# Score maxima of later attention groups: one reduction per query tile over both key halves

## The edit

A unit of the maxima of groups 1 to 3 is now one query tile of one head against both halves of the keys: two matmuls into a pair of neighbouring banks, and one reduction over both. There are 16 units per group in place of 32, and the four banks are a ring of two pairs. Group 0's spare units, one more in every even position up to 10, become one more pair in positions 0, 4 and 8. Two units (four matmuls) are still filled early, but none is read before the first query addition. The start phase (group 0's own maxima, with separate parts for the two halves) is as before. The turned maxima use the first bank of a pair.

```diff
-        UNITS = HG * QT * 2
+        UNITS = HG * QT
         def unit(u):
-            j, rest = divmod(u, 2 * QT)
-            return j, rest // 2, rest % 2
+            return divmod(u, QT)
+        A_PAIRS = A_RING // PAIR
...
-                at_once = 3 - p % 2 if g == 0 and p < 12 else 2
+                at_once = 1 + (g == 0 and p < 12 and p % 4 == 0)
...
-        EARLY, EARLY_READ = 4, 1
+        EARLY, EARLY_READ = 2, 0
...
         def a_bank(n):
-            return ring_ps[:, n % A_RING, :]
+            return ring_ps[:, n % A_PAIRS * PAIR:(n % A_PAIRS + 1) * PAIR, :]
...
                 dve.wait_ge(a_filled, n + 1)
-                j, q, h = unit(u)
-                dve.tensor_reduce(neg_max_part[:, h, q, j:j + 1], a_bank(n), AX.X, ALU.max,
+                j, q = unit(u)
+                dve.tensor_reduce(neg_max_part[:, 0, q, j:j + 1], a_bank(n), AX.XY, ALU.max,
                                   negate=True).then_inc(a_drained, 1)
...
-                    dve.tensor_tensor(out, neg_max_part[:, 0], neg_max_part[:, 1], ALU.min).then_inc(max_joined, 1)
+                    dve.tensor_tensor(out, neg_max_part[:, 0], neg_max_part[:, 1 if t == 0 else 0], ALU.min).then_inc(max_joined, 1)
...
             def maximum(t, u):
-                wait(pe, a_drained, n - A_RING + 1)
+                wait(pe, a_drained, n - A_PAIRS + 1)
...
-                pe.matmul(a_bank(n), query[t % 2][:, q * P:(q + 1) * P], keys[t % len(keys)][h][:, j, :],
-                          start=True, stop=True).then_inc(a_filled, 1)
+                for h in range(2):
+                    ins = pe.matmul(a_bank(n)[:, h, :], query[t % 2][:, q * P:(q + 1) * P], keys[t % len(keys)][h][:, j, :],
+                                    start=True, stop=True)
+                ins.then_inc(a_filled, 1)
             def turn_max(t):
-                wait(pe, a_drained, n - A_RING + 1)
+                wait(pe, a_drained, n - A_PAIRS + 1)
...
-                u = ("max", 1, PAIRS_OF_MAX - 2 + n // 2)
+                u = ("max", 1, PAIRS_OF_MAX - 2 + n)
```

More of the change, by code:

```diff
@@ L1373, in _ @@
                             dve.wait_ge(a_filled, n + 1)
-                            queries_with_max(t, a_bank(n), a_drained)
+                            queries_with_max(t, a_bank(n)[:, 0, :], a_drained)
                         if u == UNITS - 1:
@@ L1518, in maximum @@
                 n = place(t, u)
-                j, q, h = unit(u)
-                wait(pe, a_drained, n - A_RING + 1)
+                j, q = unit(u)
+                wait(pe, a_drained, n - A_PAIRS + 1)
                 if u == 0:
                     pe.wait_ge(query_placed[t % 2], 16 * PARTS * (t // 2 + 1))
-                if (q, h) == (0, 0):
+                if q == 0:
                     pe.wait_ge(key_placed[j], placed(t))
-                pe.matmul(a_bank(n), query[t % 2][:, q * P:(q + 1) * P], keys[t % len(keys)][h][:, j, :],
-                          start=True, stop=True).then_inc(a_filled, 1)
+                for h in range(2):
+                    ins = pe.matmul(a_bank(n)[:, h, :], query[t % 2][:, q * P:(q + 1) * P], keys[t % len(keys)][h][:, j, :],
+                                    start=True, stop=True)
+                ins.then_inc(a_filled, 1)
             def turn_max(t):
                 n = place(t, TURN)
-                wait(pe, a_drained, n - A_RING + 1)
+                wait(pe, a_drained, n - A_PAIRS + 1)
                 pe.wait_ge(max_ready, t + 1)
                 for q in range(QT):
-                    ins = pe.transpose(a_bank(n)[:, q * P:(q + 1) * P], max_cols[:, q, :], ident)
+                    ins = pe.transpose(a_bank(n)[:, 0, q * P:(q + 1) * P], max_cols[:, q, :], ident)
                 ins.then_inc(a_filled, 1)
```

## The program it belongs to

```python
q = apply_rope(heads(x @ Wq + bq)); k = apply_rope(heads(x @ Wk + bk)); v = heads(x @ Wv + bv)
scores = jnp.einsum('bhqd,bhkd->bhqk', q, k) / math.sqrt(Dh)   # H = 16, Dh = 8, S = 1024
attn = jax.nn.softmax(scores, axis=-1)                         # subtracts the maximum over the keys
out = jnp.einsum('bhqk,bhkd->bhqd', attn, v)
x = x + (out.transpose(0, 2, 1, 3).reshape(B, S, d) @ Wo + bo)
```

## Baseline

| what | value |
| --- | --- |
| median time | 297.76 us |
| profiled execution: time, span of its slowest core | 297.59 us, 295.7 us |
| spans of the 8 cores | 295.0 to 295.7 us |
| TensorE busy | 282.2 us (95%) |
| VectorE busy | 227.1 us (77%) |
| ScalarE busy | 195.2 us (66%) |
| granted TensorE clock, mean by core | 0.997 to 1.0 |

### Its profile

How to read it: one execution, slowest core, us unless ns; L and a number is a source line. 1 busy time by engine, 2 the same in 40 slices (tenths; PEclk the granted TensorE clock), 3 DMA queues, 4 the chain that set the end, 5 groups by cost and what they waited for, 6 DMA issues and landing times. The chain is left out here.

```text
span 295.7 us, 3938 instructions; the slowest of 8 cores (295.0 to 295.7 us)
## 1 busy us (share of the span) xinstructions
PE 282.2 (95%) x1317; PEld 189.5 (64%) x1317; DVE 227.1 (77%) x424; ACT 195.2 (66%) x297; POOL 42.2 (14%) x43
## 2 busy tenths in 40 slices
PE   7888999999999998899999999999989989999995
PEld 3556888888888876676545545455434567788872
DVE  4599999877888999999999897988620363767684
ACT  1598787787686653631766676676779616987761
POOL 4020081000100002893000010001010017000000
PEclk9999999999999999999999999999999999999998
DMA  4857909022111110022110111000000000051101
GB/s 134 247 133 187 263 9 168 19 71 71 36 39 35 42 42 21 15 32 34 28 42 0 19 24 47 2 0 10 0 2 9 2 1 0 18 178 57 35 1 35
DMA packets 14373, 15.61 MB, mean 53 GB/s; under 512 B 2130, under 2 KB 8954, under 8 KB 14226
## 3 DMA queue, kind: packets, MB, share of 16 engines
q1 hardware_dynamic: 14354, 15.37, 20.9%
HBM read 12.70 MB, written 0.31 MB: 44 GB/s over the span
## 5 line engine op out<-in xcount | busy, mean ns | idle before, releaser
L827 ACT ACTIVATE ffn_h<-ffn_h_ps,kept_b_col 128x512 f32<-128x512 f32 x96 | 61.2, 690 | 28.0 <-PE ffn_h_ps L102 26.6
L678 DVE TENSOR_TENSOR ffn_h_lo<-ffn_h,ffn_h_hi 128x1024 fp32r<-128x1024 f32 x48 | 58.4, 1221 | 20.9 <-ACT ffn_h_hi L833 20.8
L1446 ACT ACTIVATE kept_region<-attn_all_ps 128x512 f32<-128x512 f32 x96 | 50.5, 605 | 28.0 <-PE attn_all_ps L1562 27.7
L1302 DVE TENSOR_REDUCE kept_neg_max_part<-attn_all_ps 128x1 f32<-128x512 f32 x96 | 59.9, 681 | 7.1 <-PE attn_all_ps L1526 7.0
L102 PE MATMUL ffn_h_ps<-kept_turned,kept_w_hi 128*128 128x512 f32 x192 | 64.4, 400 | 0.8 <-ACT ffn_h L827 0.8
L833 ACT ACTIVATE ffn_h_hi<-ffn_h 128x1024 fp32r<-128x1024 f32 x48 | 50.8, 1063 | 0.9 <-PE ffn_y_ps L102 0.9
L102 PEld LDWEIGHTS ffn_h_ps<-kept_turned,kept_w_hi 128*128 128x128 f32 x192 | 36.0, 189 | 11.3 <-ACT ffn_h L827 2.3
L102 PE MATMUL ffn_y_ps<-ffn_h_hi,kept_w_hi 128*128 128x512 f32 x96 | 38.7, 403 | 1.4 <-DVE ffn_h_lo L678 1.3
L102 PE MATMUL ffn_h_ps<-kept_turned,kept_w_lo 128*128 128x512 f32 x96 | 37.2, 397 | 0.9 <-DVE kept_w_lo L694 0.9
L102 PE MATMUL ffn_y_ps<-ffn_h_lo,kept_w_hi 128*128 128x512 f32 x96 | 37.7, 393 | 0.0
L102 PE MATMUL ffn_y_ps<-ffn_h_hi,kept_w_lo 128*128 128x512 f32 x96 | 37.5, 391 | 0.0
(11 more groups left out here) (182 smaller groups left out, 330.0 us busy)
## 6 DMA issues: line engine op xcount, KB each, us to landing
ffn_c_wide<-combine_weights SPq DMA_DIRECT2D x24, 256.0 KB, 4.6
kept_region<-in_W SPq DMA_DIRECT2D x16, 256.0 KB, 5.9
kept_rope<-in_rope SPq DMA_DIRECT2D x1, 1024.0 KB, 7.1
kept_x_all<-in_x SPq DMA_DIRECT2D x2, 256.0 KB, 5.1
kept_turned<-kept_high_k SPq DMA_DIRECT2D x24, 16.0 KB
kept_region<-in_W SPq DMA_DIRECT2D x1, 320.0 KB, 3.2
kept_first_query<-kept_high_q SPq DMA_DIRECT2D x4, 64.0 KB, 2.0
attn_query<-kept_high_q SPq DMA_DIRECT2D x4, 64.0 KB, 2.4
```

Of the source, the lines that this page charges most:

```text
L678: dve.tensor_tensor(h_lo[:, i % 2, c], h[:, i % H_RING, c], h_hi[:, i % 2, c].bitcast(F32), ALU.subtract).then_inc(lo_ready, 1)
L827: act.activation(h[:, i % H_RING, c, :], h_ps[:, c, :], ACT.Gelu_apprx_tanh, bias=kept.b_col[:, e * HC + c:e * HC + c + 1]).then_inc(gelu_ ...
L1302: dve.tensor_reduce(neg_max_part[:, h, q, j:j + 1], a_bank(n), AX.X, ALU.max, negate=True).then_inc(a_drained, 1)
L1446: act.activation(prob[:, k % 2, pair * PAIR + n, :], s_bank(g * EXPS + PAIR * p + n), ACT.Exp, scale=SCALE).then_inc(exp_done, 1)
```

## Timing with the edit

New time over old: 1.0095, so slower.

The changed kernel takes 300.67 us against 297.76 us before, a ratio of 1.0095 (95% interval 1.0081 to 1.0108): slower by 2.9 us. The forecast was 299.3 us, 1.5 us slower, with a range up to 300.5: the side was right, the loss was about twice the forecast, and the time lies just outside the range.

What follows compares the result with a forecast made beforehand. The prediction took TensorE, not VectorE, to set the pace where these maxima are made. It added 1.0 (bursts) + 0.2 (first refill) + 0.3 (turns) = 1.5 us of loss, giving 299.3 us, range 298.0 to 300.5.

Steps and rivals of the forecast that it cites:

- TensorE sets the pace and the saved VectorE time is worth nothing: Maxima of groups 1 to 3, made in groups 0 to 2: TensorE keeps all its matmuls, so saved VectorE time gains nothing.
- 6.9 us of saving: VectorE's reductions: one of 1.22 us replaces two of 0.68 us, about 0.14 us for each of 48 pairs.
- The first refill of group 0 comes 0.2 us late: Start of group 0: no unit is read before the first query addition, so the first refill costs about 0.2 us.
- Two bursts of three pairs: Group 0, from positions 4 and 8: three pairs come close together, TensorE stands about 0.5 us, twice: 1.0 us.
- Near each turn of the maxima one tight wait of about 0.15 us: Near each turn of the maxima: an estimated wait of about 0.15 us, twice, 0.3 us in all.
- In the other periods nothing is paid: Remaining periods: banks come free 0.9 us or more before they are wanted, so no cost.
- The way to the other side: Bursts hidden as VectorE catches up, later groups' transitions start about 0.4 us earlier each: 296.9 us; faster by over 0.2%: 0.09.

## Afterwards

### Why the forecast had the side right and about half the size

**The main cause.** The change made the unit in which PSUM is handed back coarser on the path of the engine that sets the pace. TensorE makes maxima into a ring of four banks; as four single banks each is held for one reduction of 0.68 us, as two pairs each is held for one of 1.22 us. Where pairs come closer together than VectorE reads them, TensorE stands, and nothing behind it can go on. With the reduction cut to one bank of the pair (0.68 us, so that it leaves out half of the keys) and TensorE's program untouched the attention stage took 93.25 us, against 95.78 us with the change and 93.05 us before, and the kernel 1.0006 of the time before (interval 0.9983 to 1.0029) instead of 1.0095. That cut also halves VectorE's reading, which by itself gains something at the start of the stage; but with both banks read, each by itself, so that VectorE had all its old work again, the stage was still 1.6 us shorter than with the change.

**TensorE sets the pace and the saved VectorE time is worth nothing: right.** VectorE's busy time on the maxima fell by 3.0 us and its idle time before them rose by 4.9 us. The forecast named 6.9 us of saving from the recorded means; that figure was too large, as records of a series overlap, but nothing hung on it. The Trainium skill, VectorE: DVE Perf Modes, section The TRN2 errata — SBUF-src ops pay a fixed extra latency per instruction, has a fixed 120 cycles and one per element at 0.96 GHz for a VectorE read from PSUM, which gives an estimate of 0.66 and 1.19 us for the two operations; the trace is close, with 0.68 and 1.22 us. What merging saves per pair in a series is smaller than the 0.14 us between those records: 2 x 0.62 against 1.16 us.

**The first refill of group 0 comes 0.2 us late, as nothing is read before the first query addition: right.** First score to first weighted sums grew from 3.94 to 4.20 us. With each bank read by itself, but still nothing read early, it was 4.17 us, and with half of each pair left unread 3.75 us.

**Two bursts of three pairs (two in position 4 or 8 of group 0, one in the next) cost 0.5 us each: the mechanism was right, the size too small.** Two periods with one burst grew from 6.53 to 7.23 us, 0.7 us. TensorE stood 0.58 us and not 0.49, of which 0.06 us lie between the end of the reduction and the start of the matmul that it released; and the first matmul behind a wait costs about 0.11 us more, as its weight load waited for the same release and starts with it, where in a stream it is done while the matmul before runs. With the pairs of group 0 placed wider apart (one behind both scores of each position, the extra ones behind the weighted sums) the stage was 0.69 us shorter, half of what the bursts had cost; moving the extra pairs alone gave 0.42 us.

**"Near each turn of the maxima one tight wait of about 0.15 us": this is the step that failed.** At a group's end the maxima are transposed into the ring, from which VectorE adds them to the queries. The loss there measured 0.6 us, twice: the three periods around the end of a group grew from 10.00 to 10.59 us and from 9.96 to 10.57 us. The forecast took the size from no row. The turned maxima are themselves an entry of the ring. With two slots they fill one, the pair of maxima just ahead of them fills the other, and the next pair must wait for that pair's whole 1.22 us reduction, which starts only 0.43 us behind the pair's own second matmul; TensorE stands 0.51 us and then pays 0.10 us for the restart. With the turned maxima made ahead of that pair and nothing else changed, 1.06 us of the stage came back and the ratio fell to 1.0061 (1.0041 to 1.0081).

**In the other periods nothing is paid: right.** In the middle of group 1 they took 3.04 to 3.06 us before and after, and that stretch and all from the end of group 1 on differ by 0.02 us or less. The margin was thinner than the 0.9 us that the forecast gave as the least: in group 0 one slot was released at 153.53 us and filled again at 154.25 us, 0.72 us later.

The parts measured on the slowest cores are 0.26 + 1.35 + 1.20 us, less 0.03 us for the rest: 2.78 us, against 0.2 + 1.0 + 0.3 forecast. Most of the miss is the turn (0.9 us), then the bursts (0.35 us). The way to the other side that the forecast named, bursts hidden by VectorE's saved time, could not open: a burst waits for the length of a single read, and idle time of the reader before it does not shorten that. VectorE had stood idle for 0.69 us before the read of a burst's first pair, and TensorE stood all the same.

How far the cause goes: reading each bank by itself, in the changed order, gave 94.17 us, so 1.1 us of the loss stays even with half the hold. On the slowest core 0.23 us of it lie before the first sums, 0.55 us in the two bursts, where three pairs still want six banks within a period of a ring of four, and 0.4 us at the two group ends, where the turned maxima still took a whole slot; that this slot is the reason there was not measured by itself. And pairs are not bound to lose 2.7 us: with wider spacing and the turned maxima moved the stage was 94.09 us, 1.04 us over the kernel before, and the time 1.0014 of before (0.9988 to 1.0039), an interval that holds both no loss and the whole 1.04 us. No kernel with pairs was faster than the one before.

### What to carry to other kernels

Before merging operations on a reader that is not the bottleneck, compare the time for which one merged operation holds its buffer with the time in which the producer comes back to that slot, at the tightest place of the schedule and not on average. List every entry of the ring, small ones too: with two slots one odd entry leaves the producer a ring of one. Then lay out those few places from the timeline, entry by entry, and charge each stop of TensorE its standing time and a restart.

### What the runs showed of the hardware

A stop of TensorE cost more than its wait: two maximum matmuls in a row behind a wait took 0.73 us together, and 0.61 to 0.63 us in a stream, so each stop cost about 0.11 us beside its wait. It cost this even where the wait itself was nil: with the reduction cut to one bank the third pair of a burst started at 148.22 us, wanted at 148.21, and took 0.73 us too, its weight load starting with it. The same 0.1 us stands behind every row of weighted sums, before the change as after, with no idle time of TensorE ahead of it: after the change the score at 145.99 us is followed by the next matmul at 146.33 us, 0.34 us later and not 0.23, and its weight load starts with it too. From the end of a reduction to the start of the matmul that it released 0.05 to 0.06 us passed in the rows looked at.
